# Token tiles transposed on TensorE in place of the DMA queue, in a one-core attention and expert kernel

## The chip, the cores and the metric

The kernel runs on one core of a Trainium2 chip. The metric is the device time of one execution in microseconds, the median of three runs before the change. Engines: TensorE (PE), VectorE (DVE), ScalarE (ACT), GpSimd (POOL) and SyncE (SP), whose queue issues nearly all DMAs.

## What is computed

A gated cross-attention block and a mixture of experts, on x of 32 x 128 rows of 512 numbers:

```python
x = x + jnp.tanh(g_xattn[0]) * _L0_xattn_ref(_layernorm(x, axis=-1), ctx_512, ctx_512)
x = x + jnp.tanh(g_ffn[0]) * _L0_ffn_ref(_layernorm(x, axis=-1), ...)

# inside the second, for the 4096 rows xt; 7 routed experts, the best 2 per row, and one shared one
u = jnp.einsum('nh,ehi->eni', xt, Wup) + bup[:, None, :]
g = jax.nn.silu(jnp.einsum('eni,eij->enj', u, Wgate) + bgate[:, None, :]) * u
eo = jnp.einsum('enj,ejh->enh', g, Wdown) + bdown[:, None, :]
out = jnp.einsum('ne,enh->nh', probs, eo)
su = (xt @ Wsu + bsu).reshape(N, NS, I)
sg = jax.nn.silu(su @ Wsg + bsg) * su
so = (sg @ Wsd + bsd).sum(axis=1)
out = out + so
```

Each expert is three layers of 512 x 512: up, gate and down.

## The kernel before

**Two stages.** Until about 400 us the kernel computes the attention, 32 batches of 128 rows, with rows, keys and weights split into a high and a low f16 half. Then it normalises the rows again, stores both halves of each as 1024 f16 numbers in the DRAM tensor `xnd`, and computes the router's logits. The expert stage follows.

**The tiles of the expert stage.** It works on 51 tiles of 256 rows, numbered i. Tiles 0 to 7 ("early") are the first half of the shared expert's rows, tiles 8 to 42 ("routed") hold the rows sorted by expert, two slots of 128 rows each, of which each slot has its own expert, and tiles 43 to 50 ("late") are the rest of the shared expert. `over_tiles` calls `tile(half, par, kind, following)` with i = 2 * half + par on every engine; `par` picks one of two buffers.

**One tile on TensorE.** `tile` (L1723) runs `gate_l(i)`, then `up(i + 1)`, then `down(i)`. Up and gate are `feature_layer` (L1665): 96 matmuls of 128 columns in a routed tile, 48 of 256 columns in a shared one. Up reads `xT[:, par]`, the tile's rows transposed, 8 blocks of 128 x 128 (2 halves x 4) for each 128 rows. Down is 24 matmuls of 512 columns (L1716). The layers run in the written order, and each waits for what it reads.

**The other engines, each in its own written order.** ScalarE takes up's results out of PSUM as `u` with the bias from `bb` (L928) and gate's as `sl` (L938). VectorE splits `u` into `uhl` (L1275, L1277), which gate reads, forms `ghl` (L1284 to L1289), which down reads, and takes down's results to `yb` (L1296) with the bias `bd`. In tiles 0 to 7 it also computes the routing (the chain of L1159 to L1262). In tiles 8 to 23 it adds the early tiles' results, and in the late ones the late ones' and the gathered `ysl` rows (L1306, L1326) to `X`.

**Where `xT` comes from.** For tiles 0 and 1, TensorE transposes rows that still lie in `xhl`: `tr_x` (L1630), 16 transposes into `PS[3]`, from where ScalarE (L914) and VectorE (L1267) copy one half each into `xT` (`evac_x`). For the others SyncE issues transposing DMAs, two a tile. In the shared tiles `load_x` (L446) reads `xnd`. In routed ones GpSimd first gathers the rows from `xnd` into `xs` (`gather`, L754, an indirect DMA), and `turn_x` (L453) transposes `xs` into `xT`. A gather waits until the DMA has emptied its `xs` buffer.

**SyncE's queue.** `turn(i, par, half)` (L498) is one routed tile on it. In order: read the expert numbers, wait for gate layer i and load the gate weights of tile i + 1; wait for up layer i + 1 and load the up weights of tile i + 2; transpose the rows of tile i + 3; wait for down layer i and load the down weights of tile i + 1; store `yb` (`store_slots`); load the biases of tile i + 2 (`load_bias`, L426). The weight and bias loads have a condition: where the expert is the same as before, nothing is moved. Each of these waits holds all that is behind it on the queue. In the early tiles the loop of L483 does `load_x(i + 2)` and then `store_y(i)`.

**The rank matmuls.** In tile 1 TensorE runs `ranks` (L1655), two matmuls into the second half of `PS[3]`, the half into which `tr_x` writes the second 128 rows; VectorE reads them in `scan` (L1189) and raises `rnk_read`.

Of the kernel before, what the change touches and what calls it, by code (L numbers as in the profile page):

```python
# [22 lines left out]
P = 128  # L23
NB = 32
HID = 512
KT = HID // P
# [18 lines left out]
SLOT_TILES = R_COLS // 2  # L45
# [25 lines left out]
def program(nc, a, out):  # L71
    ctx = ExitStack()
    phase = ExitStack()
    with ctx:
# [133 lines left out]
        bi_in = [[sem(f"bi_in{j}{s}") for s in range(2)] for j in range(2)]  # L208
        xT_in = [sem(f"xT_in{j}") for j in range(2)]
        xg_in = [sem(f"xg_in{j}") for j in range(2)]  # L210
# [83 lines left out]

        def own_rows(i):

            return isinstance(i, int) and i < 2

# [26 lines left out]
        def _(sp):  # L325
# [115 lines left out]

            def turned(par, t):

                return xT[:, par, :, :, t * P:(t + 1) * P].rearrange("p h k c -> p (h k) c")

            def load_x(i, par, b):  # L446

                sp.wait_ge(S["l1_done"], 2 * i - 2)
                sp.nop(nofuse=True)
                for t in range(2):  # L450
                    sp.dma_start_transpose(turned(par, t), xnd[bass.ds((b + t) * P, P), :]).then_inc(xT_in[par], 16)

            def turn_x(i, par, half):  # L453

                sp.wait_ge(S["l1_done"], 2 * i - 2)
                sp.wait_ge(xg_in[par], 32 * (half - SH_A // 2 + 1))
                sp.nop(nofuse=True)
                for t in range(2):
                    sp.dma_start_transpose(turned(par, t), xs[:, par, t, :]).then_inc(xT_in[par], 16)  # L459

# [15 lines left out]
            for par in range(2):  # L476
                load_bias(E_R, par, 0, always)
            sp.wait_ge(S["x1_ready"], NB)
            for j in range(4):
                sp.wait_ge(x2_out[j], 16 * (NB // 4))  # L480


            for i in range(SH_A - 2):  # L483
                load_x(i + 2, i % 2, 2 * i + 4)
                store_y(i, i % 2)
                if i == 0:
                    for par in range(2):
                        sp.wait_ge(w_out[par], 16 * (NB // 2))
                if i < 3:
                    first_layer(i, 1)  # L490
# [6 lines left out]

            def turn(i, par, half):  # L498

                j = i - SH_A  # L500
                e1, c1 = experts(j + 1), others(j + 1, 1)
                for t in range(2):
                    sp.wait_ge(S["l2_done"], 2 * i + t + 1)
                    load_layer(1, e1[t], t, c1[t])
                e2, c2 = experts(j + 2), others(j + 2, 1)
                for t in range(2):
                    sp.wait_ge(S["l1_done"], 2 * i + t + 3)
                    load_layer(0, e2[t], t, c2[t])
                if half is None:
                    load_x(SH_B0, 1, EARLY)  # L510
                else:
                    turn_x(i + 3, 1 - par, half + 1 + par)
                for t in range(2):
                    sp.wait_ge(S["l3_done"], 2 * i + t + 1)
                    load_layer(2, e1[t], t, c1[t])
                store_slots(i, par)
                b2 = others(j + 2, 2)
                for t in range(2):
                    load_bias(e2[t], par, t, b2[t])
# [13 lines left out]
            store_y(i - 1, 0)  # L533
            for n in range(2):
                turn_x(SH_A + n, n, SH_A // 2)
            for t in range(2):
# [9 lines left out]
            for t in range(2):  # L546
                sp.wait_ge(S["l1_done"], 2 * i + t + 3)
                load_layer(0, e[t], t, c[t])
            turn_x(SH_A + 2, 0, SH_A // 2 + 1)

# [13 lines left out]
            with sp.Fori(first, first + EARLY // 2 - 1) as h:  # L564
                for par in range(2):
                    turn(2 * h + par, par, h)
                    early_row(h - first + 1, par)
            with sp.Fori(first + EARLY // 2 - 1, SH_B0 // 2 - 1) as h:
                for par in range(2):
                    turn(2 * h + par, par, h)  # L570
            turn(SH_B0 - 3, 0, None)

            i = SH_B0 - 2
            e, c = experts(SLOT_TILES - 1), others(SLOT_TILES - 1, 1)
            for t in range(2):
                sp.wait_ge(S["l2_done"], 2 * i + t + 1)
                load_layer(1, e[t], t, c[t])
            load_x(SH_B0 + 1, 0, EARLY + 2)
            sp.wait_ge(S["l1_done"], 2 * i + 4)
# [5 lines left out]
            load_bias(E_R, 1, 0, always)  # L585
            i = SH_B0 - 1
            sp.wait_ge(S["l2_done"], 2 * i + 2)
            load_layer(1, E_R, 1, always)
# [30 lines left out]
        def _(g):  # L619
# [133 lines left out]

            def gather(i, par, half):  # L754


                g.wait_ge(xT_in[par], 32 * (half - 1))
                g.nop(nofuse=True)
                g.tensor_copy(ixr[:, par, :], idx[:, bass.ds(2 * (i - SH_A), 2)]).then_inc(S["ix_ready"], 1)  # L759
                g.wait_ge(S["ix_ready"], i - SH_A + 1)  # L760
                g.nop(nofuse=True)
                for t in range(2):
                    g.indirect_dma_start(out=xs[:, par, t, :], out_offset=None, in_=xnd,  # L763
                                         in_offset=bass.IndirectOffsetOnAxis(ap=ixr[:, par, t:t + 1], axis=0)).then_inc(xg_in[par], 16)
            with g.Fori(SH_A // 2, SH_B0 // 2) as h:
                for par in range(2):
                    gather(2 * h + par, par, h)
            gather(SH_B0 - 1, 0, SH_B0 // 2)


# [26 lines left out]
        def _(act):  # L797
# [150 lines left out]
            def tile(half, par, kind, following):  # L948
                i = 2 * half + par
                if following is not None and own_rows(i + 1):  # L950
                    evac_x(i + 1, 1 - par)
                if isinstance(i, int) and i == 1:
                    act.wait_ge(S["rt_sel"], 1)
                    act.activation(ex[:, :, :], sel[:, :, :], ACT.Exp).then_inc(S["rt_exp"], 1)
                gate_out(i, par, kind)
                if following is not None:
                    up_out(i + 1, 1 - par, following, half + par)
# [4 lines left out]
        def _(v):  # L962
# [433 lines left out]
            def tile(half, par, kind, following, early=None, late=None):  # L1396


                i = 2 * half + par
                if following is not None and own_rows(i + 1):  # L1400
                    evac_x(i + 1, 1 - par)
# [54 lines left out]
        def _(pe):  # L1456
# [172 lines left out]

            def tr_x(i):  # L1630
                for t in range(2):
                    pe.wait_ge(S["x2l_ready"], NB - 3 + 2 * i + t)
                    need(pe, S["xTv_ready"] if t else S["xTa_ready"], i)
                    src = PS[3][:, t, :].bitcast(F16).rearrange("p (n c) -> p n c", c=P)
                    for n in range(2 * KT):
                        ins = pe.transpose(src[:, n, :], xhl[:, 2 * i + t, n // KT, (n % KT) * P:(n % KT + 1) * P], id16[:, :])
                    ins.then_inc(S["xt_done"], 1)

            def four(i, last):
                for k in range(4):  # L1640
                    if not (last and k == 3):
                        tr_x2(i + (k + 1) // 4, (k + 1) % 4)
                    if last and k == 3:
                        pe.wait_ge(S["exp_done"], UNITS * NB)
                        pe.wait_ge(S["att_ready"], 2 * NB)
                        tr_x(0)
                    gates(i, k)
                    if not last or k < 2:
                        warm()
# [5 lines left out]
            def ranks():  # L1655

                pe.wait_ge(S["rt_mask"], 1)
                pe.wait_ge(S["xTv_ready"], 2)
                mv = msum[:, :, :].rearrange("p b e -> p (b e)")
                pe.matmul(RNK.rearrange("p b e -> p (b e)"), tri[:, :], mv, start=True, stop=True).then_inc(S["rt_cnt"], 1)  # L1660
                pe.matmul(CNT.rearrange("p b e -> p (b e)"), one16[:, :], mv, start=True, stop=True).then_inc(S["rt_cnt"], 1)
# [17 lines left out]
            def up(i, par, kind, half):  # L1679
                if own_rows(i):  # L1680
                    pe.wait_ge(S["xTa_ready"], i + 1)
                    pe.wait_ge(S["xTv_ready"], i + 1)
                else:
                    pe.wait_ge(xT_in[par], 32 * half)
                feature_layer(0, PS[0], lambda x, k: xT[:, par, x, k, :], i, par, kind, half, S["u_ready"], S["l1_done"])
# [37 lines left out]
            def tile(half, par, kind, following):  # L1723
                i = 2 * half + par
                if isinstance(i, int) and i == SH_A - 2:
# [7 lines left out]
                    ins.then_inc(S["idT"], 1)  # L1733
                if following is not None and own_rows(i + 1):
                    tr_x(i + 1)
                gate_l(i, par, kind, half)
# [41 lines left out]
```

## Time and profile before

| | us |
|---|---|
| median of 3 runs | 1242.8 (1238.7 to 1246.94) |
| the profiled execution | 1242.8 |
| its span, first to last instruction | 1240.7 |
| TensorE busy | 1154.8 |
| VectorE busy | 818.6 |
| ScalarE busy | 535.8 |
| GpSimd busy | 388.8 |
| DMA queue of SyncE, share of 16 engines | 47.9% |

How to read it: a busy time is the union of an engine's instructions, so matmuls that overlap in the pipeline count once. Bracketed text in a timeline is the engine's idle time before the row and what ended it. SPq stands for SyncE's queue of DMA instructions; the time of its rows is that of issuing them, not of the transfer.

### The profile page before, as it was taken

How to read it: one execution, taken by the hardware profiler on the slowest of the kernel's cores; microseconds unless marked ns; L12 is line 12 of the kernel's file. 1: busy time of each engine (PE TensorE's matmuls, PEld its weight loads, DVE VectorE, ACT ScalarE, POOL GpSimd, SP SyncE). 2: the span in 40 equal slices, each digit the busy share in tenths (PEclk: the TensorE clock that was granted, in tenths of full speed). 3: DMA queues.
4: the chain of work that ended last, by engine and by line, in shares of the span. 5: the costliest groups of instructions: out<-in, count | busy, mean ns of one | idle time of the engine just before them, and what ended most of it. 6: DMA issues, size and time to landing. Idle time of an engine off the chain costs nothing.

```text
span 1240.7 us, 38694 instructions
## 1 busy us (share of the span) xinstructions
PE 1154.8 (93%) x14378; PEld 844.5 (68%) x14378; DVE 818.6 (66%) x1421; ACT 535.8 (43%) x1082; POOL 388.8 (31%) x454
## 2 busy tenths in 40 slices
PE   3878889999979999989899999999999999999998
PEld 2534444554456777778688887888888888877775
DVE  4888989999979689544444544544444444447898
ACT  2767779989889322122222222222222222222221
POOL 4465766666750000111111111111111110006762
PEclk9988999999979999999999999999999999999999
DMA  5675456565575253586644467435943346249985
GB/s 182 209 261 178 156 171 204 197 201 207 188 255 212 69 129 103 202 224 162 197 124 119 135 202 221 110 104 162 262 116 101 101 126 179 68 142 216 290 261 177
DMA packets 190496, 214.65 MB, mean 173 GB/s; under 512 B 115168, under 2 KB 115680, under 8 KB 190432
## 3 DMA queue, kind: packets, MB, share of 16 engines
q1 hardware_dynamic: 179712, 178.66, 47.9%
q0 software_dynamic: 10720, 35.14, 9.6%
q8 instruction: 41, 0.67, 0.2%
q14 instruction: 23, 0.19, 0.0%
HBM read 324.34 MB, written 64.49 MB: 313 GB/s over the span
## 4 chain that ended last, share of the span: by engine, by line
PE 51%; DVE 14%; SPq 12%; issue 9%; DMA 6%; POOL 3%; ACT 3%; DVEq 1%; ACTq 0%; POOLq 0%
PE PS L1675 29%; PE PS L1716 14%; DVE negm L1023 6%; SPq L459 3%; SPq L424 3%; PE PS L1496 3%; DMA bd<-in_bdown 2%; DMA qB<-negT 2%; PE PS L1530 2%; SPq L386 1%; SPq L420 1%; PE PS L1516 1%; ACT x2n L893 1%; POOL whl L708 1%; DVE xn L1009 1%
## 5 line engine op out<-in xcount | busy, mean ns | idle before, releaser
L1675 PE MATMUL PS<-uhl,wb 128*128 128x128 f16 (+1 forms) x4128 | 280.4, 229 | 8.5 <-DVE uhl L1277 7.9
L1675 PEld LDWEIGHTS PS<-uhl,wb 128*128 128x128 f16 x4128 | 264.9, 98 | 31.1 <-DVE uhl L1277 6.7
L1675 PE MATMUL PS<-xT,wb 128*128 128x128 f16 (+1 forms) x4128 | 279.8, 229 | 4.3 <-DVE gate L1164 1.6
L938 ACT ACTIVATE sl<-PS,bb 128x128 f32<-128x128 f32 (+1 forms) x344 | 106.9, 388 | 406.6 <-PE PS L1675 406.6
L1675 PEld LDWEIGHTS PS<-xT,wb 128*128 128x128 f16 x4128 | 264.0, 98 | 13.5 <-DVE gate L1164 1.7
L1716 PE MATMUL PS<-wb,ghl 128*128 128x512 f16 x1200 | 267.2, 379 | 1.2 <-DVE ghl L1289 1.2
L1716 PEld LDWEIGHTS PS<-wb,ghl 128*128 128x128 f16 x1200 | 115.9, 98 | 131.6 <-DVE ghl L1289 1.5
L928 ACT ACTIVATE u<-PS,bb 128x128 f32<-128x128 f32 (+1 forms) x344 | 106.8, 388 | 197.8 <-PE PS L1675 133.1
L759 POOL COPY ixr<-idx 128x2 int32 (+1 forms) x35 | 8.2, 233 | 549.1 <-DMA xT<-xs 406.7
L1023 DVE TENSOR_REDUCE negm<-PS 128x8 f16<-128x1024 f32 x128 | 155.2, 1212 | 26.2 <-PE PS L1496 25.5
L1284 DVE TENSOR_TENSOR g<-sl,u 128x512 f32<-128x512 f32 x102 | 70.5, 692 | 150.9 <-ACT sl L938 150.8
L826 ACT ACTIVATE Pt<-PS 128x1024 f32<-128x1024 f32 x128 | 130.9, 1022 | 37.0 <-PE PS L1516 34.7
L1275 DVE CAST uhl<-u 128x512 f16<-128x512 f32 x102 | 44.8, 439 | 123.3 <-ACT u L928 123.3
L1296 DVE SCALAR_TENSOR_TENSOR yb<-PS,bd 128x512 f32<-128x512 f32 x102 | 69.2, 688 | 68.8 <-PE PS L1716 68.8
L1496 PE MATMUL PS<-kT,qT 32*128 32x128 f16 (+1 forms) x2048 | 89.2, 228 | 18.2 <-DVE negm L1023 15.1
L1496 PEld LDWEIGHTS PS<-kT,qT 32*128 32x128 f16 (+1 forms) x2048 | 66.6, 99 | 55.9 <-issue 29.6
L708 POOL TENSOR_TENSOR whl<-wst,whl 128x1536 f16<-128x1536 f32 x32 | 99.4, 3107 | 10.4 <-ACT whl L841 10.4
L763 POOL DMA_INDIRECT xs<-xnd,ixr x70 | 72.6, 1038 | 38.2 <-POOL ixr L759 26.5
L1530 PE MATMUL PS<-Pt,Va 128*32 128x512 f32 x512 | 73.8, 651 | 0.6 <-ACT Pt L826 0.6
L1277 DVE TENSOR_TENSOR uhl<-u,uhl 128x512 f16<-128x512 f32 x102 | 71.1, 697 | 3.5
L1289 DVE TENSOR_TENSOR ghl<-g,ghl 128x512 f16<-128x512 f32 x102 | 70.8, 694 | 3.5
L703 POOL TENSOR_TENSOR X<-X,att 128x512 f32<-128x512 f32 (+1 forms) x32 | 41.2, 1287 | 98.8 <-DVE att L1040 98.7
(159 smaller groups left out, 1201.4 us busy)
## 6 DMA issues: line engine op xcount, KB each, us to landing
wb<-wsc SPq DMA_DIRECT2D x219, 1024.0 KB
wst<-in_wall SPq DMA_DIRECT2D x32, 768.0 KB, 6.0
wsc<-whl SPq DMA_DIRECT2D x32, 768.0 KB, 4.4
ysl<-yb SPq DMA_DIRECT2D x43, 512.0 KB
bd<-in_bdown SPq DMA_DIRECT2D x74, 256.0 KB
X<-in_x SPq DMA_DIRECT2D x8, 1024.0 KB, 6.5
qB<-qT SPq DMA_DIRECT2D x32, 256.0 KB, 2.9
xnd<-xhl SPq DMA_DIRECT2D x32, 256.0 KB, 2.0
```

Of the source, the lines that this page charges most:

```text
L708: g.tensor_tensor(whl[:, par, :, 1, :], wst[:, par, :, :], whl[:, par, :, 0, :], ALU.subtract).then_inc(S["wlo_ready"], 1)
L763: g.indirect_dma_start(out=xs[:, par, t, :], out_offset=None, in_=xnd, in_offset=bass.IndirectOffsetOnAxis(ap=ixr[:, par, t:t + 1], axis=0 ...
L826: act.activation(Pt[:, u, :, :].rearrange("p h s -> p (h s)"), Tb[:, :, :].rearrange("p o c -> p (o c)"), ACT.Exp, scale=float(D) ** -0.5) ...
L928: ins = act.activation(u32[:, par, m, ts], bank_of(PS[0], t, m, kind), ACT.Identity, bias=bb[:, par, s, 0, m:m + 1], scale=1.0 / WS)
L938: ins = act.activation(sl[:, m, ts], bank_of(PS[1], t, m, kind), ACT.Silu, bias=bb[:, par, bias_slot(kind, t), 1, m:m + 1], scale=1.0 / WS)
L1023: v.tensor_reduce(negm[:, u // 2, u % 2 * 8:u % 2 * 8 + 8], Mb[:, :, :].rearrange("p o (m t) -> p (o m) t", t=CTX), AX.X, ALU.max, negate= ...
L1277: v.tensor_tensor(uhl[:, 1, ms, ts], u32[:, par, ms, ts], uhl[:, 0, ms, ts], ALU.subtract).then_inc(S["ul_ready"], 1)
L1289: v.tensor_tensor(ghl[:, 1, ms, ts], g32[:, ms, ts], ghl[:, 0, ms, ts], ALU.subtract).then_inc(S["gl_ready"], 1)
L1496: ins = pe.matmul(Mb[:, odd, m * P:(m + 1) * P], qT[part, quad, u // 2, m, :], kT[part, quad, w, u // 2, :], start=w == 0, stop=w == 1)
L1530: ins = pe.matmul(AT[VW * c:VW * (c + 1), :], Va[:, quad, 4 * hf + c, :], heads, start=True, stop=True)
L1675: ins = pe.matmul(bank_of(bank, t, m, kind), wb[:, j, l, k, w, m * P:(m + 1) * P], rhs(x, k)[:, ts], start=(n == 0), stop=(n == len(TERMS) ...
L1716: ins = pe.matmul(PS[2][:, t, :], ghl[:, x, k, t * P:(t + 1) * P], wb[:, j, 2, k, w, :], start=(n == 0), stop=(n == len(TERMS) - 1))
```

## The change

All tiles now go through `tr_x` on TensorE. It stands ahead of `gate_l(i)` for tile i + 1, reads the rows from `xs` for tiles from 2 on, and waits for them by `tokens`. SyncE's `turn_x` is gone, and `load_x` is a plain load from `xnd` into `xs`. ScalarE and VectorE copy `PS[3]` into `xT` for every tile (`evac_x`). `up` always waits for these copies. The loads for tiles 2 and 3 are issued before the first loop, those for tiles 43 and 44 somewhat later than before. A gather waits for `xt_done`, the transposes on TensorE two tiles back. The ranks wait for one copy more (`xTv_ready` 3), and the second half of `tr_x(3)` waits for `rnk_read`.

```diff
+        def tokens(kind, half, par):
+            if kind == "routed":
+                return xg_in, 32 * (half - SH_A // 2 + 1)
+            return xs_in, 32 * (half if kind == "early" else half - SLOT_TILES // 2 + par - 1)
...
             def load_x(i, par, b):
-                sp.wait_ge(S["l1_done"], 2 * i - 2)
-                sp.nop(nofuse=True)
+                if not (isinstance(i, int) and i < 4):
+                    need(sp, S["xt_done"], 2 * i - 2)
                 for t in range(2):
-                    sp.dma_start_transpose(turned(par, t), xnd[bass.ds((b + t) * P, P), :]).then_inc(xT_in[par], 16)
-            def turn_x(i, par, half):
-                sp.wait_ge(S["l1_done"], 2 * i - 2)
-                sp.wait_ge(xg_in[par], 32 * (half - SH_A // 2 + 1))
-                sp.nop(nofuse=True)
-                for t in range(2):
-                    sp.dma_start_transpose(turned(par, t), xs[:, par, t, :]).then_inc(xT_in[par], 16)
+                    sp.dma_start(xs[:, par, t, :], xnd[bass.ds((b + t) * P, P), :]).then_inc(xs_in[par], 16)
...
             sp.wait_ge(S["x1_ready"], NB)
+            for i in range(2, 4):
+                load_x(i, i % 2, 2 * i)
...
             for i in range(SH_A - 2):
-                load_x(i + 2, i % 2, 2 * i + 4)
+                if i > 1:
+                    load_x(i + 2, i % 2, 2 * i + 4)
                 store_y(i, i % 2)
...
                     load_layer(0, e2[t], t, c2[t])
-                if half is None:
-                    load_x(SH_B0, 1, EARLY)
-                else:
-                    turn_x(i + 3, 1 - par, half + 1 + par)
                 for t in range(2):
                     sp.wait_ge(S["l3_done"], 2 * i + t + 1)
                     load_layer(2, e1[t], t, c1[t])
...
             store_y(i - 1, 0)
-            for n in range(2):
-                turn_x(SH_A + n, n, SH_A // 2)
...
-            turn_x(SH_A + 2, 0, SH_A // 2 + 1)
...
             e, c = experts(SLOT_TILES - 1), others(SLOT_TILES - 1, 1)
+            load_x(SH_B0, 1, EARLY)
             for t in range(2):
                 sp.wait_ge(S["l2_done"], 2 * i + t + 1)
                 load_layer(1, e[t], t, c[t])
-            load_x(SH_B0 + 1, 0, EARLY + 2)
...
             i = SH_B0 - 1
+            load_x(SH_B0 + 1, 0, EARLY + 2)
...
-                g.wait_ge(xT_in[par], 32 * (half - 1))
+                g.wait_ge(S["xt_done"], 2 * i - 2)
...
-                if following is not None and own_rows(i + 1):
+                if following is not None:
                     evac_x(i + 1, 1 - par)
...
-            def tr_x(i):
+            def tr_x(i, par, kind, half):
+                own = isinstance(i, int) and i < 2
+                if not own:
+                    come, count = tokens(kind, half, par)
+                    pe.wait_ge(come[par], count)
                 for t in range(2):
-                    pe.wait_ge(S["x2l_ready"], NB - 3 + 2 * i + t)
+                    if own:
+                        pe.wait_ge(S["x2l_ready"], NB - 3 + 2 * i + t)
                     need(pe, S["xTv_ready"] if t else S["xTa_ready"], i)
+                    if t == 1 and isinstance(i, int) and i == 3:
+                        pe.wait_ge(S["rnk_read"], 1)
                     src = PS[3][:, t, :].bitcast(F16).rearrange("p (n c) -> p n c", c=P)
                     for n in range(2 * KT):
-                        ins = pe.transpose(src[:, n, :], xhl[:, 2 * i + t, n // KT, (n % KT) * P:(n % KT + 1) * P], id16[:, :])
+                        rows = xhl[:, 2 * i + t, n // KT, (n % KT) * P:(n % KT + 1) * P] if own else xs[:, par, t, n * P:(n + 1) * P]
+                        ins = pe.transpose(src[:, n, :], rows, id16[:, :])
                     ins.then_inc(S["xt_done"], 1)
...
-                pe.wait_ge(S["xTv_ready"], 2)
+                pe.wait_ge(S["xTv_ready"], 3)
...
             def up(i, par, kind, half):
-                if own_rows(i):
-                    pe.wait_ge(S["xTa_ready"], i + 1)
-                    pe.wait_ge(S["xTv_ready"], i + 1)
-                else:
-                    pe.wait_ge(xT_in[par], 32 * half)
+                pe.wait_ge(S["xTa_ready"], i + 1)
+                pe.wait_ge(S["xTv_ready"], i + 1)
...
-                if following is not None and own_rows(i + 1):
-                    tr_x(i + 1)
+                if following is not None:
+                    tr_x(i + 1, 1 - par, following, half + par)
                 gate_l(i, par, kind, half)
```

## Rows read from the trace of the kernel before

**Rows 1.** The page's first part: span, and TensorE's busy time (share) and instructions.

```profile
span 1240.7 us, 38694 instructions
PE 1154.8 (93%) x14378; PEld 844.5 (68%) x14378; DVE 818.6 (66%) x1421; ACT 535.8 (43%) x1082; POOL 388.8 (31%) x454
```

**Rows 2.** The page's chain that ended last, shares of the span by engine.

```profile
PE 51%; DVE 14%; SPq 12%; issue 9%; DMA 6%; POOL 3%; ACT 3%; DVEq 1%; ACTq 0%; POOLq 0%
```

**Rows 3.** Timeline of TensorE, quiet routed tiles: start us, us, engine, line, operation, count.

```profile
904.81 5.52 PE L1675 MATMUL PS<-uhl,wb 128*128 128x128 f16 x96
910.17 5.52 PE L1675 MATMUL PS<-xT,wb 128*128 128x128 f16 x96
915.53 5.34 PE L1716 MATMUL PS<-wb,ghl 128*128 128x512 f16 x24
```

**Rows 4.** Timeline of TensorE, late tiles.

```profile
1116.63 5.40 PE L1675 MATMUL PS<-xT,wb 128*128 128x256 f16 x48
1121.87 5.34 PE L1716 MATMUL PS<-wb,ghl 128*128 128x512 f16 x24
1127.05 5.40 PE L1675 MATMUL PS<-uhl,wb 128*128 128x256 f16 x48
1132.29 5.40 PE L1675 MATMUL PS<-xT,wb 128*128 128x256 f16 x48
```

**Rows 5.** Windows, first to last gate layer: PE, PEld, DVE, ACT, POOL, clock, DMA, GB/s.

```profile
414.10:1222.36 808.26, 796.31 (x9426) 634.97 (x9427) 451.50 (x779) 214.18 (x684) 153.93 (x185) 1.00 0.58 161
```

**Rows 6.** Waits from 400 us on, those of TensorE: us in total, times, longest.

```profile
PE PS L1675 <- DVE uhl L1277: 7.9, 6, 2.3
...
PE PS L1675 <- DMA wb<-wsc: 2.1, 3, 1.4
...
PE PS L1675 <- DMA xT<-xs: 1.2, 1, 1.2
...
PE PS L1716 <- DVE ghl L1289: 1.2, 1, 1.2
```

**Rows 7.** Timeline of TensorE, gate layers 10 and 11.

```profile
579.25 5.52 PE L1675 MATMUL PS<-uhl,wb 128*128 128x128 f16 x96
...
597.63 2.85 PE L1675 MATMUL PS<-uhl,wb 128*128 128x128 f16 x48 [2.32 <-DVE uhl L1277]
```

**Rows 8.** Timeline of SyncE's queue in the same stretch.

```profile
580.84 4.93 SPq L459 DMA_TRANSPOSE xT<-xs  x2
586.06 0.44 SPq L386 DMA_DIRECT2D wb<-wsc  x2
...
590.70 0.35 SPq L429 DMA_DIRECT2D bd<-in_bdown  x1
```

**Rows 9.** Timeline of ScalarE in the same stretch.

```profile
595.25 1.14 ACT L928 ACTIVATE u<-PS,bb 128x128 f32<-128x128 f32 x4 [4.32 <-DMA bd<-in_bdown]
```

**Rows 10.** Timeline of TensorE, the transposes for tile 0 and what follows.

```profile
403.63 1.05 PE L1636 MATMUL PS<-id,xhl 128*128 128x128 f16 x16
404.52 0.45 PE L1620 MATMUL PS<-wrs,xhT 128*128 128x7 f16 x12
```

**Rows 11.** The instructions of tile `xT`, its two copies: min/median/max ns, first and last start.

```profile
L914 ACT ACTIVATE xT<-PS x2: 1024/1026/1027, 404.4 to 412.7; 128x1024 f16<-128x1024 f16 x2
L1267 DVE COPY xT<-PS x2: 683/688/692, 404.7 to 414.0; 128x1024 f16<-128x1024 f16 x2
```

**Rows 12.** Windows, the late tile in which VectorE is fullest (columns as in rows 5).

```profile
1138.87:1154.50 15.63, 15.63 (x120) 11.72 (x121) 15.42 (x25) 2.52 (x6) 11.33 (x14) 1.00 1.08 257
```

**Rows 13.** Timeline, GpSimd's first gather of results and the additions that wait for it.

```profile
1118.83 0.18 POOL L782 COPY ixf<-pos 128x4 int32<-128x4 int32 x1 [80.66 <-DMA ysl<-yb]
...
1132.50 1.41 DVE L1326 SCALAR_TENSOR_TENSOR X<-yg,prb,X 128x512 f32<-128x512 f32 x2 [3.24 <-DMA yg<-ysl,ixf]
...
1133.83 1.41 DVE L1326 SCALAR_TENSOR_TENSOR ob<-yg,prb,X 128x512 f32<-128x512 f32 x2
```

**Rows 14.** The instructions of line 459, the transposing DMAs of routed tiles, on SyncE's queue.

```profile
L459 SPq DMA_TRANSPOSE xT<-xs x70: 1244/1322/3637, 528.6 to 1061.5; - x70
```

More of the change, by code:

```diff
@@ L208, in program @@
         bi_in = [[sem(f"bi_in{j}{s}") for s in range(2)] for j in range(2)]
-        xT_in = [sem(f"xT_in{j}") for j in range(2)]
+        xs_in = [sem(f"xs_in{j}") for j in range(2)]
         xg_in = [sem(f"xg_in{j}") for j in range(2)]
@@ L293, in bias_loads @@
             return {"early": 1, "routed": half - SH_A // 2 + 2 - t, "late": SLOT_TILES // 2 + 3 - par}[kind]
-        def own_rows(i):
-            return isinstance(i, int) and i < 2
+        def tokens(kind, half, par):
+            if kind == "routed":
+                return xg_in, 32 * (half - SH_A // 2 + 1)
+            return xs_in, 32 * (half if kind == "early" else half - SLOT_TILES // 2 + par - 1)
         def group_of(i):
@@ L440, in store_slots @@
                 sp.dma_start(slots[bass.ds(i - SH_A, 1)].rearrange("o p t c -> (o p) t c"), yb[:, par, :, :]).then_inc(y_out[par], 16)
-            def turned(par, t):
-                return xT[:, par, :, :, t * P:(t + 1) * P].rearrange("p h k c -> p (h k) c")
             def load_x(i, par, b):
-                sp.wait_ge(S["l1_done"], 2 * i - 2)
-                sp.nop(nofuse=True)
+                if not (isinstance(i, int) and i < 4):
+                    need(sp, S["xt_done"], 2 * i - 2)
                 for t in range(2):
-                    sp.dma_start_transpose(turned(par, t), xnd[bass.ds((b + t) * P, P), :]).then_inc(xT_in[par], 16)
-            def turn_x(i, par, half):
-                sp.wait_ge(S["l1_done"], 2 * i - 2)
-                sp.wait_ge(xg_in[par], 32 * (half - SH_A // 2 + 1))
-                sp.nop(nofuse=True)
-                for t in range(2):
-                    sp.dma_start_transpose(turned(par, t), xs[:, par, t, :]).then_inc(xT_in[par], 16)
+                    sp.dma_start(xs[:, par, t, :], xnd[bass.ds((b + t) * P, P), :]).then_inc(xs_in[par], 16)
             always = {}
@@ L496, in others, with turn @@
                 return [other(j, t, back) for t in range(2)]
-            def turn(i, par, half):
+            def turn(i, par):
                 j = i - SH_A
@@ L565, in _ @@
                 for par in range(2):
-                    turn(2 * h + par, par, h)
+                    turn(2 * h + par, par)
                     early_row(h - first + 1, par)
@@ L569, in _ @@
                 for par in range(2):
-                    turn(2 * h + par, par, h)
-            turn(SH_B0 - 3, 0, None)
+                    turn(2 * h + par, par)
+            turn(SH_B0 - 3, 0)
             i = SH_B0 - 2
             e, c = experts(SLOT_TILES - 1), others(SLOT_TILES - 1, 1)
+            load_x(SH_B0, 1, EARLY)
             for t in range(2):
@@ L752, in _, with gather @@
             g.wait_ge(S["idx_ready"], 1)
-            def gather(i, par, half):
-                g.wait_ge(xT_in[par], 32 * (half - 1))
+            def gather(i, par):
+                g.wait_ge(S["xt_done"], 2 * i - 2)
                 g.nop(nofuse=True)
@@ L766, in _ @@
                 for par in range(2):
-                    gather(2 * h + par, par, h)
-            gather(SH_B0 - 1, 0, SH_B0 // 2)
+                    gather(2 * h + par, par)
+            gather(SH_B0 - 1, 0)
             for par in range(2):
@@ L1645, in four @@
                         pe.wait_ge(S["att_ready"], 2 * NB)
-                        tr_x(0)
+                        tr_x(0, 0, "early", 0)
                     gates(i, k)
@@ L1733, in tile @@
                     ins.then_inc(S["idT"], 1)
-                if following is not None and own_rows(i + 1):
-                    tr_x(i + 1)
+                if following is not None:
+                    tr_x(i + 1, 1 - par, following, half + par)
                 gate_l(i, par, kind, half)
```

## The prediction

> **What bounds the kernel now.** I read the page's busy shares first: TensorE is busy 93% of the span [rows 1]. The chain that ended last lies on TensorE for 51%, with SyncE's queue at 12% [rows 2]. Those are averages over two stages, and the change lies only in the expert stage, from about 406 us to the end. So I went on with the timeline of TensorE there.
>
> In the routed part one tile costs 5.36 us for the gate layer (904.81 to 910.17), 5.36 for the next tile's up layer [rows 3] and 5.18 for down, which has the same form everywhere (1121.87 to 1127.05, rows 4): 15.90 together, with no gap. A layer is 96 matmuls of 128 columns, so one costs 5.36 / 96 = 55.8 ns. Tiles of the shared expert take 5.24 + 5.24 + 5.18 = 15.66 us (up from 1116.63, down, gate to 1132.29) [rows 4]. Between the first gate layer (414.10) and the last one (1222.36) lie 808.26 us [rows 5]. In it run 50 gate, 50 up and 50 down layers, 15 of the gate and 15 of the up layers in the shared form: 30 x 5.24 + 70 x 5.36 + 50 x 5.18 = 791.4 us. The two matmuls of the ranks and the 64 at tile 6 are 2.4 us. So 14.4 us of 808 are stalls. Whatever is added to TensorE's stream here is paid in full, unless it fills one of those 14.4 us or removes its cause.
>
> The table of waits names the stalls [rows 6]: for `uhl` 7.9 us in 6 (one of them, 1.23 us, lies ahead of the stretch), for weights 2.1 in 3, for the transposing DMA 1.2 in one, for `ghl` 1.2 in one. A ninth kind (0.8, tile 6's wait for `y_ready`) is not touched. A stall costs its idle time plus about 0.16 us, by which a layer's busy time exceeds its step (5.52 against 5.36, rows 3): the last matmul has to drain.
>
> **The causes of the `uhl` waits.** Follow the largest, 2.32 us at 597.63 [rows 7]. TensorE began gate layer 10 at 579.25, so down layer 9 was done then, and SyncE might have issued what waits for it (down weights, store of `yb`, biases). It stood in the queue's order instead: the two transposes at 580.84 held it for 4.93 us, the weight loads went at 586.06, the last bias load at 590.70 [rows 8]. ScalarE's `u` began at 595.25, released by that bias after 4.32 us of idling [rows 9]; VectorE then splits `u`, and TensorE waits for the split. SyncE was about 6.8 us late, mostly by its transposes. The later waits for `uhl` in routed tiles, about 1 us each, have the same form.
>
> **The change, part by part.**
>
> *Added on TensorE.* 16 transposes for each of tiles 2 to 50: 49 x 16 = 784. The kernel has the same `tr_x` for tiles 0 and 1: its 16 begin at 403.63, and the next matmuls at 404.52 [rows 10]. That is 0.89 us, or 55.6 ns each, the step of any other 128-column matmul, with both semaphore waits in it. That group's busy time is 1.05 us, the price if the next layer had to wait for the drain every time. Bounds: 0.89 and 1.05 us for a tile. I take 0.89, since the next layer reads other buffers and needs nothing from the transposes: 49 x 0.89 = **43.6 us** (at 1.05: 51.5).
>
> *Added on ScalarE and VectorE.* One copy each per tile, 1.03 us and 0.69 us [rows 11]. They run under the gate layer of the tile before (5.24 or 5.36 us), which starts right behind the transposes; the up layer needs them only behind it. ScalarE is busy 214 of 808 us [rows 5] and hides its copy anywhere. VectorE, with 452 of 808, hides it in the early and routed tiles: it reaches the copy right behind the previous tile's `yb`, early in the gate layer. In early tiles 2 to 7, full of routing work, VectorE gets 0.69 us more and TensorE 0.89 us, so VectorE falls no further behind. Price without that cover: 0.69 us a tile. In the late tiles it is nearer: the fullest one holds 15.42 us of VectorE in 15.63 [rows 12]. With the copy, 16.1 against TensorE's 16.5.
>
> *One late place.* For tile 44 VectorE waits in order for the first gather of `ysl` rows: that gather starts at 1118.83, after the store of `ysl` landed, and the additions start at 1132.50, after 3.24 us of idling [rows 13]. They end about 1135.2; the copy for tile 45 then ends about 1135.9. The up layer of 45 is due at 1132.29 + 2 x 0.89 = 1134.1: a new stall of 1.9 us, in place of the 1.18 us (1.35 with the drain) before the down layer of 44. Against it, four transposing DMAs ran exactly then; without them store and gather should land earlier, and 2 us are enough to clear it. I take half of the old stall as won: **-0.7 us** (bounds +0.6 and -1.35).
>
> *Taken from SyncE.* 98 transposing DMAs, two for each of 49 tiles. The 70 of the routed tiles take 1.2 to 3.6 us of its queue each, median 1.32 [rows 14]. In the routed tiles nothing takes their place, for TensorE reads the gathered rows from `xs`. The early and late tiles get two plain loads each, at a later place in the queue twice (tiles 43 and 44), with some 5 us to spare before `tr_x` wants them. The wait for `xT` at tile 8 (1.2 + 0.16) goes with its DMA. In a routed turn SyncE comes 3 to 7 us earlier to the biases; the waits for `uhl` and for weights (6.7 + 2.1 us, in 8 places, so 10.1 with the drains) should go, except one at the up layer of tile 9: there SyncE waits for the down layer, then stores `yb` and loads four biases ahead of the weights, and I leave 0.6 us. Together **-10.9 us** (1.4 + 10.1 - 0.6). Lower bound: only the 1.4 of the `xT` wait. Upper: all 14.4.
>
> *Moved waits.* The ranks now wait for tile 2's copy, which VectorE makes a whole gate layer earlier; tile 3's second transposing waits until the ranks are read, which is done before the down layer of tile 1 ends. The gathers of GpSimd wait for `tr_x` two tiles back in place of a DMA; they have more than a tile to land in. Nothing.
>
> Sum: 43.6 - 10.9 - 0.7 = **+32.0 us**. The profiled execution took 1242.8 us (span 1240.7, so 2.1 around it), the same as the median, so 1242.8 + 32.0 = **1275 us**, 2.6% slower.
>
> **Rivals.**
>
> *The stalls stay (+42, 1285 us).* If the biases are late because of DMA traffic and not because of the queue (landing took 4.5 us and more), only the `xT` wait goes: 43.6 - 1.4. For it: each expert change still moves megabytes of weights just then. Against it: SyncE itself was 6.8 us late. Each stall would also be smaller, as `tr_x` gives 0.89 us of cover.
>
> *VectorE becomes the bound in the late tiles.* If it waits for the gather as before and never catches up: up to 3 us more, 1278. Inside the forecast's range.
>
> *Dear transposes (about 1403 us).* If each stood alone, it would last what the last of a group does (1.05 - 15 x 0.0556 = 0.22 us): 16 x 0.22 x 49 = 172, less the 11.6 won. Against it stand rows 10. The Trainium skill (TensorE: Matmul & The Clock Gate, Part 4: PE-mode transpose) has about 275 ns for one in a kernel, and says that transposes don't count as work for the clock; by that, an estimate would be 16 x 275 ns x 49 = 216 us, or 1447 us. Rows 10 have them five times cheaper. For the clock: 0.89 us of each 16.8 are transposes, the rest matmuls that follow without a gap, and the granted clock is 1.00 over the stretch, the 2.4 GHz level [rows 5].
>
> *Faster (1237 us).* TensorE's stalls could swallow the transposes, if these cost below 14.4 / 49 = 0.29 us a tile, 18 ns each. With a price of, say, 0.18 us a tile: 8.8 - 14.4 = -5.6. It decides at 18 ns; no 128-column matmul in the trace steps faster than 55 ns. That the change does nothing in time (1243) would take the same coincidence.
>
> **How the numbers follow.** Forecast (with the late-tile variant) 0.80; stalls stay 0.12; dear transposes 0.03; faster 0.02; no change 0.03. Low end: all stalls won, 43.6 - 14.4 = +29, less some 5 for the spread of the runs (1238.7 to 1246.9): 1266. High end: 1.05 us a tile and half the stalls won, 51.5 - 5.4 = +46, and 1 more for the spread: 1290. This takes in the first rival as well. A measurement of this kernel can tell about 1% (12 us) from no change; so faster 0.02, within 1% 0.03, slower 0.95.
>
> **What would show it.** Right: the step from gate layer to gate layer in quiet routed tiles goes from 15.90 to 16.79 us, in shared tiles from 15.66 to 16.55; the 16 transposes run in 0.89 us; the transposes leave SyncE's queue, which then waits for TensorE; no `uhl` wait is left at expert changes; the granted clock stays 1.00. Wrong: a step of more than 16.8 without a wait (transposes dearer), `u` still released by `bd` with TensorE idle behind it, or up layers that wait for the `xT` copies, above all at tile 45.

## The result, and the profile after

The changed kernel takes 1276.0 us in the median (1271.1 to 1278.9, 4 runs), the one before beside it 1244.4. The ratio is 1.0268, with a 95% interval of 1.0229 to 1.0306: 2.7% slower. That is 31.6 us between the two medians, and 31.0 between the spans of the two profiled executions. The forecast was 1275, in a range of 1266 to 1290.

The page of the profile after, first the span with the busy times, then the chain that ended last by engine (these answer to [rows 1, 2]):

```profile
span 1271.7 us, 40424 instructions
PE 1197.0 (94%) x15162; PEld 889.3 (70%) x15162; DVE 852.9 (67%) x1470; ACT 585.5 (46%) x1131; POOL 382.3 (30%) x454
...
PE 73%; DVE 12%; issue 5%; POOL 3%; DMA 3%; ACT 2%; SPq 1%; DVEq 1%; ACTq 0%; POOLq 0%
```

TensorE has 784 instructions more. SyncE's queue had 12% of the chain and has 1%; TensorE had 51% and has 73%. The timeline of TensorE after shows where the time went, in two quiet routed tiles (as [rows 3]):

```profile
903.50 1.06 PE L1632 MATMUL PS<-id,xs 128*128 128x128 f16 x16
904.40 5.53 PE L1671 MATMUL PS<-uhl,wb 128*128 128x128 f16 x96
909.76 5.53 PE L1671 MATMUL PS<-xT,wb 128*128 128x128 f16 x96
915.12 5.34 PE L1709 MATMUL PS<-wb,ghl 128*128 128x512 f16 x24
920.30 1.06 PE L1632 MATMUL PS<-id,xs 128*128 128x128 f16 x16
921.19 5.52 PE L1671 MATMUL PS<-uhl,wb 128*128 128x128 f16 x96
```

The 16 transposes last 1.06 us by their busy time, but the next layer starts 0.89 to 0.90 us after they did (920.30 to 921.19). From gate layer to gate layer it is 16.79 us, and was 15.90. Of the waits from 400 us on, ScalarE's for biases in the kernel before:

```profile
ACT u L928 <- DMA bd<-in_bdown: 64.8, 19, 5.6
```

and after, the same one and those of TensorE (as [rows 6]):

```profile
ACT u L916 <- DMA bd<-in_bdown: 5.4, 2, 3.8
...
PE PS L1671 <- DVE uhl L1265: 1.2, 1, 1.2
PE PS L1724 <- DVE yb L1284: 0.8, 1, 0.8
...
PE PS L1671 <- DMA wb<-wsc: 0.7, 1, 0.7
```

The one `uhl` wait left is that of tile 0, ahead of the stretch. ScalarE idled for biases 64.8 us before, in 19 waits, and 5.4 now, in two. Two rows of the timelines after show how much earlier SyncE comes, at the place of [rows 7, 8] (gate layer 10, and the last bias load of that turn):

```profile
585.32 5.52 PE L1671 MATMUL PS<-uhl,wb 128*128 128x128 f16 x96
...
589.88 0.36 SPq L431 DMA_DIRECT2D bd<-in_bdown  x1
```

That load goes out 4.6 us behind the start of the gate layer, and it was 11.5 before (579.25 to 590.70): 6.9 us earlier. The windows from the first to the last gate layer (columns as in [rows 5]):

```profile
415.00:1254.36 839.36, 837.89 (x10210) 679.47 (x10211) 485.37 (x829) 263.87 (x733) 147.37 (x185) 1.00 0.41 133
```

The stretch has grown by 839.36 - 808.26 = 31.1 us. Its work by the sum of the prediction is 791.4 + 2.4 = 793.8 us without the transposes and 793.8 + 43.6 = 837.4 with them. So stalls were 14.4 us and are 1.9. Transposes +43.6 and stalls -12.5 give the 31.1. What lies outside the stretch differs by 0.1 us: its start is 0.9 us later, its tail (1254.36 to the end) 1.0 shorter. The share of the DMA engines fell from 0.58 to 0.41; whether that mattered is tested below. The stalls are read from one profiled execution of each kernel, here and below.

### The profile page after: what moved, and what is told of

Its sections match the earlier page's. It is cut to its first block, busy times and chain, and to the rows that moved or that the text cites. A ratio compares the mean times of both kernels' runs of the same rounds, so it can differ in the third digit from the quotient of the medians.

```text
span 1271.7 us, 40424 instructions
## 1 busy us (share of the span) xinstructions
PE 1197.0 (94%) x15162; PEld 889.3 (70%) x15162; DVE 852.9 (67%) x1470; ACT 585.5 (46%) x1131; POOL 382.3 (30%) x454
## 4 chain that ended last, share of the span: by engine, by line
PE 73%; DVE 12%; issue 5%; POOL 3%; DMA 3%; ACT 2%; SPq 1%; DVEq 1%; ACTq 0%; POOLq 0%
PE PS L1671 40%; PE PS L1709 20%; DVE negm L1011 5%; PE PS L1632 3%; PE PS L1484 3%; DMA qB<-negT 2%; PE PS L1518 2%; PE PS L1504 1%; ACT x2n L881 1%; POOL whl L696 1%; PE PS L1532 1%; DMA wr<-in_wr 1%; PE PS L1526 1%; DVE X L1314 1%; DVE rec L1024 1%
## 5 line engine op out<-in xcount | busy, mean ns | idle before, releaser
L1671 PEld LDWEIGHTS PS<-uhl,wb 128*128 128x128 f16 x4128 | 263.5, 98 | 10.1 <-DVE uhl L1265 1.4
L902 ACT ACTIVATE xT<-PS 128x1024 f16<-128x1024 f16 x51 | 52.2, 1023 | 231.3 <-PE PS L1632 231.3
L751 POOL DMA_INDIRECT xs<-xnd,ixr x70 | 67.4, 963 | 38.0 <-POOL ixr L747 27.3
```

What stands on the lines that cost most here:

```text
L1671: ins = pe.matmul(bank_of(bank, t, m, kind), wb[:, j, l, k, w, m * P:(m + 1) * P], rhs(x, k)[:, ts], start=(n == 0), stop=(n == len(TERMS) ...
```

## The experiments

Two things stayed to be shown: that the transposes cost what their step says, and why the stalls went. For the second there are three theories. (1) SyncE's queue was full, and it lost its transposing DMAs. (2) The DMA traffic of the transposes made the loads late. (3) The tile simply got longer, by 0.89 us of TensorE, which gives SyncE room whether its DMAs go or stay.

**Only 2 of the 16 transposes.** This kernel leaves out 14 of the 16 blocks of each `xT`. The routing doesn't read them, and the weight loads are as many as before (219).

```diff
--- the changed kernel
-                    for n in range(2 * KT):
+                    for n in range(2 * KT if own else 1):
```

> The changed kernel with 2 of the 16 transposes per tile on TensorE (tiles 2 to 50); the other 14 blocks of xT are left out, everything else is as changed. Theory (price and gain are separate: 55.6 ns for each transpose, and the stalls went because SyncE's queue lost its transposing DMAs): 49 x 14 x 0.0556 = 38.1 us less than the changed kernel's 1276, so about 1238, below the kernel before (1244); hardly a wait for uhl in the routed tiles though a tile takes only 16.0 us. Rival A (the stalls went because a longer tile gives SyncE more time): the stalls of about 10 us return, 1248. Rival B (a group of transposes has a fixed price, the drain): less than 38 us come back, 1243 or more.

Measured: 1243.8 us (1238.6 to 1246.0), ratio to the kernel before 0.9983 (0.9961 to 1.0005). TensorE's timeline:

```profile
888.18 0.28 PE L1632 MATMUL PS<-id,xs 128*128 128x128 f16 x2
888.29 5.52 PE L1671 MATMUL PS<-uhl,wb 128*128 128x128 f16 x96
893.65 5.52 PE L1671 MATMUL PS<-xT,wb 128*128 128x128 f16 x96
899.01 5.34 PE L1709 MATMUL PS<-wb,ghl 128*128 128x512 f16 x24
904.20 0.28 PE L1632 MATMUL PS<-id,xs 128*128 128x128 f16 x2
```

Two transposes take 0.11 us, and a tile 16.02 us in place of 16.79: 0.77 us for 14, 55 ns each. There is no fixed price of a group; rival B is out. No routed tile waits for `uhl`, with a tile only 0.11 us longer than before. So the longer tile isn't needed for the cure, and rival A in its strict form is out as well. But the time missed 1238 by some 6 us. From the first to the last gate layer it is 804.5 us, of which 793.8 + 49 x 0.11 = 799.2 are work. The other 5.3 us are stalls. They show at `up(9)` (0.95 us), at tile 6 (0.8), ahead of one early gate layer that waits for `uhl` (0.34), and in late tiles as here:

```profile
1164.97 0.68 DVE L1255 COPY xT<-PS 128x1024 f16<-128x1024 f16 x1
1165.57 0.68 DVE L1272 TENSOR_TENSOR g<-sl,u 128x512 f32<-128x512 f32 x1
1165.72 0.84 ACT L926 ACTIVATE sl<-PS,bb 128x256 f32<-128x256 f32 x2 [1.70 <-PE PS L1671]
1165.87 5.41 PE L1671 MATMUL PS<-xT,wb 128*128 128x256 f16 x48 [0.18 <-issue]
```

VectorE's copy of `xT` ends at 1165.65, and the up layer, due at 1165.52, starts at 1165.87. The latest one starts 1.0 us late, at 1214.85. In the changed kernel no up layer waits for that copy; its late tile is 0.8 us longer, which is room for VectorE too. So 3.4 us of the 6 are stalls beyond the changed kernel's 1.9. The rest isn't traced to a place: the attention stage, which no kernel here changes, ends at other times in each profiled execution (the first gate layer starts between 412.5 and 420.8 us over the eight profiles, at 420.8 in this one and at 415.0 in the changed kernel's), and a median of ten runs can't tell it from the edit.

**Spare transposes, DMAs kept.** The other half of the change alone.

```diff
--- the kernel before
                     tr_x(i + 1)
+                if following is not None and not own_rows(i + 1):
+                    pe.wait_ge(S["xTa_ready"], 2)
+                    spare = PS[3][:, 0, :].bitcast(F16).rearrange("p (n c) -> p n c", c=P)
+                    for n in range(4 * KT):
+                        pe.transpose(spare[:, n % 8, :], id16[:, :], id16[:, :])
                 gate_l(i, par, kind, half)
```

> The kernel before with 16 spare transposes of the identity ahead of the gate layer of each tile from 1 to 49; the DMAs stay as before. Theory: 43.7 us added; the waits for uhl and weights stay in SyncE's order and each is only shortened by the 0.89 us that the transposes cover and by what the longer tile gives SyncE, so some 5 of 10 us are kept: about 1282. Rival A (a longer tile alone cures the stalls): 1244 + 43.7 - 11 = 1277, with no uhl wait left at expert changes. Rival (TensorE's waits swallow the transposes): below 1260.

Measured: 1280.3 us (1274.8 to 1284.6), ratio 1.0276 (1.0235 to 1.0317), which overlaps with the changed kernel's. The time alone can't tell 1282 from 1277; the trace has to. First to last gate layer: 843.1 us, 3.8 more than in the changed kernel. I had expected some 5 us of stalls to stay, at the expert changes among them. No wait at an expert change did. The timeline of TensorE at the one place that matters:

```profile
545.29 5.53 PE L1675 MATMUL PS<-xT,wb 128*128 128x128 f16 x96 [0.36 <-DMA xT<-xs]
...
556.73 5.52 PE L1675 MATMUL PS<-uhl,wb 128*128 128x128 f16 x96
564.73 6.97 PE L1675 MATMUL PS<-xT,wb 128*128 128x128 f16 x96 [2.47 <-DMA wb<-wsc]
...
594.40 5.52 PE L1675 MATMUL PS<-uhl,wb 128*128 128x128 f16 x96
599.76 5.52 PE L1675 MATMUL PS<-xT,wb 128*128 128x128 f16 x96
```

The stalls are 843.1 - 793.8 - 43.6 = 5.7 us, and they lie at tiles 6, 8 and 9; after 565 us TensorE waits for nothing until the last tile. So 8.7 of the 12.5 us come back with the DMAs still on SyncE's queue, from the longer tile alone: theory 3 is enough by itself for the expert changes. The last bias load of the turn at gate layer 10 goes out 7.5 us behind it (594.40 to 601.92), between 11.5 and 4.6. What removing the DMAs is worth on top is 3.8 us by these two executions. 1.4 of them are a layer at a lower clock (the one of 6.97 us above; see the last section), and the times of the two kernels are not apart beyond their intervals, so this size is not firm.

**Four spare transposes.** As above, with `range(4)`.

> As e2_spare with 4 spare transposes a tile instead of 16: 49 x 0.22 = 10.9 us added to TensorE. If room for SyncE is what cures the stalls, even 0.22 us a tile keeps it from falling as far behind: of 14.4 us of stalls some 9 are left, about 1250 in all. If only the cover of the transposes counted (0.22 us for each of 8 stalls): 1254.

Measured: 1252.8 us, ratio 1.0077 (1.0051 to 1.0103). First to last gate layer 817.3; less 793.8 and 10.9, stalls of 12.6 us. The count of `uhl` waits fell from 6 to 4 and their sum from 7.9 to 3.7 us, but the wait for `xT` at tile 8 grew to 2.4 us and that for weights at tile 9 to another 2.4, with 1.5 us of lower clock behind it. I had expected some 9 us of stalls. 12.6 is what covering each of 8 stalls by 0.22 us would leave, and the time lies between the 1250 and the 1254. The last bias load of the turn at gate layer 10 goes out 10.8 us behind it, hardly earlier than the 11.5 before. So this run doesn't settle whether the cure grows with the dose.

**The transposing DMAs behind the biases.** If only the order on SyncE's queue is at fault, this mends it.

```diff
--- the kernel before, in turn()
                     load_layer(0, e2[t], t, c2[t])
-                if half is None:
-                    load_x(SH_B0, 1, EARLY)
-                else:
-                    turn_x(i + 3, 1 - par, half + 1 + par)
...
                     load_bias(e2[t], par, t, b2[t])
+                if half is None:
+                    load_x(SH_B0, 1, EARLY)
+                else:
+                    turn_x(i + 3, 1 - par, half + 1 + par)
```

> The kernel before, with the transposing DMAs of a routed turn moved behind the down weights, the store and the biases on SyncE's queue; same DMAs, same bytes, nothing on TensorE. Theory (the biases were late in the queue's order): they go out 3 to 7 us earlier, the waits for uhl at expert changes and for weights shrink from about 8 us to 1 or 2: 1237 to 1239. Rival (the biases were late because of DMA traffic): the same as before, 1244.

Measured: 1249.2 us (1243.9 to 1257.0, 6 runs), ratio 1.0047 (1.0017 to 1.0078): not 6 us faster, and if anything half a per cent slower. The profiled execution is the fastest of the six; its stretch from the first to the last gate layer is 811.1 us, so stalls of 17.3. The waits of TensorE:

```profile
PE PS L1675 <- DMA wb<-wsc: 10.1, 6, 3.1
...
PE PS L1675 <- DVE uhl L1277: 2.4, 2, 1.2
```

The `uhl` waits at expert changes are gone, as said (one of the two is tile 0's, one tile 8's). In their place TensorE waits for weights: 2.1 us became 10.1. With the transposes last in a turn, the next turn's first loads are late instead of this turn's biases. Its queue around the first of them:

```profile
584.84 3.53 SPq L459 DMA_TRANSPOSE xT<-xs  x2
588.58 0.41 SPq L560 DMA_DIRECT2D ys<-ysl  x1
592.41 5.35 SPq L386 DMA_DIRECT2D wb<-wsc  x6
```

TensorE's gate layer waits at 598.50 for weights issued from 592.41 on. So the order decides who is late.

**The same, and the first transposes ahead of a store.** As above, and `turn_x` for tiles 8 and 9 ahead of `store_y(6)`.

> As e3_turn_last, and the transposing DMAs of tiles 8 and 9 also go ahead of the store of tile 6 instead of behind it. Theory: the wait for xT at tile 8 (1.2 us) goes as well, and the biases of tile 8 come earlier, so another 1.4 to 3 us less: about 1235. Rival (that wait is the transposing DMA's own time or that of the gathers): the same as e3_turn_last.

Measured: 1245.4 us (1243.8 to 1252.3), ratio 1.0002 (0.9981 to 1.0023). The wait for `xT` at tile 8 is gone, so it was indeed the place in the queue; the `uhl` wait of tile 8 grew to 1.8 us and the waits for weights stay (13.5 us in the profiled execution, which at 1252.3 is the slowest of the ten). The 1235 is missed: a draw with the kernel before.

**The transposing DMAs on ScalarE's queue.** Same DMAs, same bytes, TensorE as before, but SyncE relieved. This tells theories 1 and 2 apart.

```diff
--- the kernel before; SyncE's turn_x and its calls are taken out
+                    sp.wait_ge(xT_in[0], 32 * (SH_B0 // 2))
                     load_x(SH_B0, 1, EARLY)
...
                     up_out(i + 1, 1 - par, following, half + par)
+                if isinstance(i, int) and i == SH_A - 2:
+                    for n in range(2):
+                        turn_x(SH_A + n, n, SH_A // 2)
+                elif isinstance(i, int) and i == SH_A - 1:
+                    turn_x(i + 3, 1 - par, half + 1 + par)
+                elif not isinstance(i, int) and kind == "routed":
+                    turn_x(i + 3, 1 - par, half + 1 + par)
+
+            def turn_x(i, par, half):
+                act.wait_ge(S["l1_done"], 2 * i - 2)
+                act.wait_ge(xg_in[par], 32 * (half - SH_A // 2 + 1))
+                act.nop(nofuse=True)
+                for t in range(2):
+                    act.dma_start_transpose(turned(par, t), xs[:, par, t, :]).then_inc(xT_in[par], 16)
```

> The kernel before, with the transposing DMAs of the routed tiles issued by ScalarE at the end of its work for the tile three ahead (for tiles 8 and 9 at the end of tile 6), instead of by SyncE; same DMAs, TensorE does no transposes beyond those of before, and SyncE waits for the last of them ahead of its own for tile 43. Theory (SyncE's queue is full in a turn as long as a tile of 15.9 us, and anything that gives it room cures the stalls): first to last gate layer about 796 us instead of 808.3, 1232 to 1234 in all. Rival A (it is the DMA traffic of the transposes that makes loads late): 1244. Rival B (the queue of ScalarE is now held for 2.6 us or more, sl comes late and gate or down layers wait): above 1244.

Measured: 1238.6 us (1235.8 to 1242.1, 6 runs), ratio 0.995 (0.9933 to 0.9967): 0.5% faster than the kernel before, a small difference but clear of the interval, and about 3% faster than the changed one. First to last gate layer 799.2 us, so stalls of 5.4 and 9.0 won; I had expected 796 us and 1232 to 1234 in all, so this misses by 3 us in the stretch. ScalarE's timeline and queue in a quiet tile:

```profile
908.05 1.14 ACT L916 ACTIVATE u<-PS,bb 128x128 f32<-128x128 f32 x4 [1.70 <-PE PS L1691]
...
910.92 1.25 ACTq L960 DMA_TRANSPOSE xT<-xs  x1
...
912.19 1.37 ACTq L960 DMA_TRANSPOSE xT<-xs  x1
918.51 1.14 ACT L926 ACTIVATE sl<-PS,bb 128x128 f32<-128x128 f32 x4 [6.71 <-PE PS L1691]
```

ScalarE issues them between `u` and `sl`, where it idles for 6.7 us anyway, so rival B is out. The DMA engines' share in the stretch is 0.59, and was 0.58 [rows 5]. With the traffic unchanged in size the stalls at the expert changes are gone. The transposing DMAs also run at another moment of the tile, but moving them in time on SyncE's own queue brought nothing in the two runs above. So theory 2 is out as the cause of these stalls, and 1 is shown. Not every load lands sooner: at 879.90 `u` starts on a bias load issued at 872.81 or earlier, over 7 us, and it was 4.6 us in [rows 8, 9] (590.70 to 595.25). They are issued early enough, the last one 5.2 us behind gate layer 10, so TensorE waits for none of them. The waits left are 1.28 us for `xT` at tile 8 and 2.09 for weights at tile 9.

Two views sum it up. The first is SyncE's waits for TensorE's down layers between 540 and 1090 us, before, after, with 16 spare transposes and on ScalarE's queue (total, times, longest):

```profile
SPq L386 <- PE PS L1716: 15.2, 10, 6.5
```

```profile
SPq L388 <- PE PS L1709: 133.7, 62, 10.0
```

```profile
SPq L386 <- PE PS L1716: 29.1, 18, 7.3
```

```profile
SPq L390 <- PE PS L1732: 111.9, 61, 11.5
```

An engine that waits has room. Before, SyncE waited for a down layer 10 times in some 34 tiles, of two waits each, so in most turns it came too late to wait. 0.89 us a tile of more length doubles its rest, from 15.2 to 29.1 us. Taking the DMAs away gives it 3.3 us of rest a tile on ScalarE's queue (111.9 / 34), and 3.9 in the changed kernel, where the tile is longer as well. The second view is the first weight loads of SyncE's turns in the kernel before, at an expert change and then in quiet tiles:

```profile
575.88 4.66 SPq L386 DMA_DIRECT2D wb<-wsc  x4
594.98 4.33 SPq L386 DMA_DIRECT2D wb<-wsc  x4
...
899.36 3.95 SPq L386 DMA_DIRECT2D wb<-wsc  x4
...
914.25 3.96 SPq L386 DMA_DIRECT2D wb<-wsc  x4
...
928.63 3.94 SPq L386 DMA_DIRECT2D wb<-wsc  x4
```

None of these turns holds a wait for another engine. The turn at the expert change lasts 19.1 us and the quiet ones 14.9 and 14.4, against 15.9 us of TensorE's tile. So an expert change puts SyncE 3.2 us behind, and a quiet turn wins back 1.0 to 1.5. Transposing DMAs hold the queue for 4.9 us of the first turn [rows 8] and 2.6 of each quiet one.

## Why the prediction was right, and where it was not

- **What bounds the kernel.** Right. The sum over the layers left 14.4 us of stalls; 43.6 us were added to TensorE, and the time grew by all of it but the 12.5 us of stalls that went.
- **The price of the transposes.** Right: 0.89 us a tile forecast, 0.89 to 0.90 in the timeline, 55 ns for each by the run with 2 of 16. 43.6 us stands.
- **The stalls won.** Right in size, 11.6 us forecast and 12.5 measured. The reason given, "SyncE comes 3 to 7 us earlier ... the waits should go", holds: it came 6.9 us earlier at gate layer 10, and the run on ScalarE's queue cures the expert changes with nothing else changed on TensorE. But it is not the whole of the cause. Relief of the queue alone won 9.0 us, against 10.9 in the sum, and the longer tile alone won 8.7, which I had counted only as 0.89 us of cover in a rival. The step that is wrong in the prediction is this one: it left out that a longer tile gives SyncE room. The two overlap, so the error hardly showed in the sum, and that it did not is luck.
- **One wait left at tile 9.** Forecast 0.6 us, measured 0.69 and the drain. In the other runs it is 0.95 to 2.47 us, so the closeness says little.
- **The late place at tile 45.** Forecast -0.7 us between +0.6 and -1.35; the whole 1.35 was won. Of its reasons one held. The store of `ysl` landed no sooner: issued at 1139.41, waited for until 1146.14, 6.7 us, and 6.5 before (1112.31 to 1118.83). The gathers did: 3.8 us in the median, and 5.1 before, and VectorE no longer waits for them. Its copy for tile 45 ends at 1160.5, and the up layer starts at 1161.18, as it would in any case. But the run with spare transposes has no stall there either, with 2.57 us of waiting for that gather, so the longer tile alone covers it.
- **The copies on ScalarE and VectorE.** Right: hidden, in the changed kernel. With hardly a longer tile, in the run with 2 of 16, some late up layers start 0.3 to 1.0 us late.
- **The rivals.** That stalls stay as DMA traffic: out, by the run on ScalarE's queue. Dear transposes: out, at 55 ns each and a granted clock of 1.00 over the stretch, which holds 784 of them. The Trainium skill (TensorE: Matmul & The Clock Gate, Part 4: PE-mode transpose) has about 275 ns for one in a kernel; as the price of one in a dense stream this trace doesn't bear that out. Faster: out, since the stalls would have had to swallow 18 ns each.

## What to carry to other kernels

Where one engine is busy nearly all the time, work moved onto it costs its full step (here 43.6 us paid, 12.5 won back), however much the moved work troubled another queue; count first what its stalls add up to, since no more than that can be won back. A queue that issues for everybody can be full while the DMA engines are not (their share here was 0.58). If reordering it only moves the wait from one reader to another, take work off it onto an engine that idles at a known place. When two things relieve the same bottleneck, a forecast of the sum can be right with only one of them named, so test each half alone.

## What was not expected of the hardware

After some waits TensorE's next layer ran slower. With spare transposes, the 96 matmuls that follow the 2.47 us wait at 564.73 take 6.80 us to the next layer in place of 5.36. The windows of that layer and the next:

```profile
564.73:571.53 6.80, 6.80 (x96) 6.80 (x97) 1.73 (x3) 1.14 (x4) 0.89 (x2) 0.78 0.86 204
571.53:576.70 5.17, 5.17 (x27) 2.36 (x25) 2.40 (x5) 1.14 (x4) 1.21 (x2) 1.00 0.39 104
```

The granted clock is 0.78 there, a mix of the 1.2 and the 2.4 GHz level, and 1.00 right after. The same happened after a wait of 2.41 us in the run with four spare ones (0.77), and after 4.95 and 1.94 us in the one with the first transposes ahead of a store (0.60 and 0.66). After 2.09 us at the same place in the run on ScalarE's queue it stayed 1.00, after 3.11 us in the run with the DMAs behind the biases too, after 2.44 us at tile 8 in the run with four spare ones, and after the 2.32 us of [rows 7] in the kernel before. So a stall of 2 to 3 us can cost another 1.4 us, or nothing. Why the one and not the other was not tried.
